# Pre-norm attention and expert kernel: a second, column-wise read of x, and a rearranged head

### What is the reference?

```python
x = x + attn(layernorm(x))       # the part around the change
    q  = (xn @ Wqa  @ Wqb ).reshape(b, s, 16, 8)
    kv = (xn @ Wkva @ Wkvb).reshape(b, s, 4, 8, 2)
    q, k = rope(q), rope(k)
    w  = softmax(where(causal, -inf, q k^T * 8**-0.5))
    out = (w v) @ Wout + bout
x = x + ffn(layernorm(x))        # 8 experts, top 2, wi / wo shared, LoRA per expert
```

### Which lines change?

x is also read from memory with features on the partitions, straight into `x_t`; the four transposes, their fillers and the two ScalarE copies are gone. The large weights are issued only when all three reads of x have landed. The first weights are centred by two ScalarE activations instead of three VectorE operations. Nine fillers in place of 8 + 1 + 1 stand ahead of the first product. On VectorE, one subtraction of the second half of the queries (`high_rest(1)`) moves ahead of the wait for the transposed keys.

```diff
             sp.dma_start(x_sb[:, 0:2, :], x[:, 0:2, :]).then_inc(x_in[0], 16)
             sp.dma_start(x_sb[:, 2:KT, :], x[:, 2:KT, :]).then_inc(x_in[1], 16)
+            sp.dma_start(x_t[:, :], x_rows).then_inc(xt_in, 16)
+            for arrived in (x_in[0], x_in[1], xt_in):
+                sp.wait_ge(arrived, 16)
             sp.dma_start(wbig[:, :], w_big).then_inc(big_in, 16)
...
-            for half in range(2):
-                act.wait_ge(xt_full, half + 1)
-                nc.scalar.activation(x_t[:, 2 * half * P:2 * (half + 1) * P], bank(half)[:, 0:2 * P], ACT.Copy).then_inc(xt_done, 1)
+            act.wait_ge(wa_in, 16)
+            nc.scalar.activation(wa_scaled[:, :], wa[:, 0:P], ACT.Identity, scale=-1.0 / E, accum_out=wa_mean[:, :]).then_inc(centring, 1)
+            act.wait_ge(centring, 1)
+            nc.scalar.activation(wa_centred[:, :], wa[:, 0:P], ACT.Identity, bias=wa_mean[:, 0:1]).then_inc(centring, 1)
...
             token_stats(0)
-            dve.wait_ge(wa_in, 16)
-            nc.vector.tensor_reduce(wa_sum[:, :], wa[:, 0:P], AX.X, ALU.add).then_inc(centring, 1)
-            dve.wait_ge(centring, 1)
-            nc.vector.tensor_scalar(wa_mean[:, :], wa_sum[:, :], -1.0 / E, None, ALU.mult).then_inc(centring, 1)
-            dve.wait_ge(centring, 2)
-            nc.vector.tensor_scalar(wa_centred[:, :], wa[:, 0:P], wa_mean[:, 0:1], None, ALU.add).then_inc(centring, 1)
             token_stats(1)
...
             high_part(1)
+            high_rest(1)
             dve.wait_ge(k_full, 1)
             for keys in (slice(0, S // 2), slice(S // 2, S)):
                 nc.vector.tensor_copy(k_t[:, 0, keys], bank(K_BANK).bitcast(BF16)[:, keys]).then_inc(k_copied, 1)
-            high_rest(1)
             mid_part(1)
...
-            keep_warm(8, HEAD_WARM)
-            pe.wait_ge(ident_done, 1)
-            for half in range(2):
-                pe.wait_ge(x_in[half], 16)
-                for i in range(2):
-                    last = nc.tensor.transpose(bank(half)[:, i * P:(i + 1) * P], x_sb[:, 2 * half + i, :], ident_f[:, :])
-                last.then_inc(xt_full, 1)
-                keep_warm(1, HEAD_WARM)
-
-            pe.wait_ge(centring, 3)
+            keep_warm(9, HEAD_WARM)
+            pe.wait_ge(centring, 2)
             nc.tensor.matmul(bank(6)[:, 0:2 * G * D], wa_centred[QL:QL + KVL, :], wa[QL:QL + KVL, P:P + 2 * G * D],
                              start=True, stop=True)
...
             keep_warm(2, HEAD_WARM)
-            pe.wait_ge(xt_done, 2)
+            pe.wait_ge(xt_in, 16)
             pe.wait_ge(wkv_done, 1)
...
+                "x_rows": np.ascontiguousarray(x[core // 2][key_of[core % 2].T.reshape(-1)].T), "tables": tables[core % 2]}
```

More of the change, by code:

```diff
@@ L90, in a_done, with bass_preln_attention_moe @@
     return a_place(name, g)[1] + A_READS.get((name, g), 1)
-def bass_preln_attention_moe(nc, x, w_a, w_big, rows, tables, y):
+def bass_preln_attention_moe(nc, x, x_rows, w_a, w_big, rows, tables, y):
     with ExitStack() as ctx:
@@ L102, in bass_preln_attention_moe @@
         wa = sb("wa", [QL + KVL, 2 * P])
-        wa_sum = sb("wa_sum", [QL + KVL, 1])
+        wa_scaled = sb("wa_scaled", [QL + KVL, P])
         wa_mean = sb("wa_mean", [QL + KVL, 1])
@@ L234, in bass_preln_attention_moe @@
         x_in = [sem("x_in0"), sem("x_in1")]
+        xt_in = sem("xt_in")
         wa_in, tab_in, big_in, row_in, y_out = sem("wa_in"), sem("tab_in"), sem("big_in"), sem("row_in"), sem("y_out")
@@ L242, in bass_preln_attention_moe @@
         bn1_done, stats1, eps1_done, rstd1_done = sem("bn1_done"), sem("stats1"), sem("eps1_done"), sem("rstd1_done")
-        xt_full, xt_done = sem("xt_full"), sem("xt_done")
         kv_full, q_full = sem("kv_full"), sem("q_full")
@@ L1124 @@
         query_of.append(query)
-    in_maps = [{**shared, "x": np.ascontiguousarray(x[core // 2][key_of[core % 2]]), "tables": tables[core % 2]}
+    in_maps = [{**shared, "x": np.ascontiguousarray(x[core // 2][key_of[core % 2]]),
+                "x_rows": np.ascontiguousarray(x[core // 2][key_of[core % 2].T.reshape(-1)].T), "tables": tables[core % 2]}
                for core in range(CORES)]
@@ L1129 @@
     args = [nc.dram_tensor(k, in_maps[0][k].shape, F32, kind="ExternalInput").ap()
-            for k in ("x", "w_a", "w_big", "rows", "tables")]
+            for k in ("x", "x_rows", "w_a", "w_big", "rows", "tables")]
     y = nc.dram_tensor("y", (P, QT, E), F32, kind="ExternalOutput").ap()
```

### Where does the old version spend its time?

One profiled execution on the slowest core, in us unless ns is written; L12 is line 12 of the kernel. 1 busy time (PEld: TensorE's weight loads), 2 busy tenths in 40 slices (PEclk: granted clock), 3 DMA queues, 4 the chain that ended last, 5 costly groups with the idle time before them and its releaser, 6 DMA issues.

```text
span 52.6 us, 1272 instructions; the slowest of 8 cores (51.8 to 52.6 us)
## 1 busy us (share of the span) xinstructions
PE 45.0 (86%) x486; PEld 28.0 (53%) x488; DVE 33.8 (64%) x110; ACT 26.1 (50%) x58; POOL 10.7 (20%) x38
## 2 busy tenths in 40 slices
PE   4999999998888855899999649978999889999910
PEld 2346467434655734565645425625486359889900
DVE  3149343796999999999609999000448787819240
ACT  0732220374995165875992995794113244780000
POOL 4981850043000470652400000000003100000000
PEclk9999999999999999999999999999999999999999
DMA  0397892000000000000000000000000000000003
GB/s 0 108 325 165 293 195 58 6 0 0 0 0 0 12 0 0 6 0 0 12 0 0 0 0 12 0 0 0 0 0 0 0 6 0 0 12 0 0 7 93
DMA packets 1126, 1.73 MB, mean 33 GB/s; under 512 B 128, under 2 KB 992, under 8 KB 1120
## 3 DMA queue, kind: packets, MB, share of 16 engines
q1 hardware_dynamic: 720, 1.39, 10.9%
q10 hardware_dynamic: 400, 0.26, 1.6%
HBM read 1.51 MB, written 0.13 MB: 31 GB/s over the span
## 4 chain that ended last, share of the span: by engine, by line
PE 56%; DVE 30%; ACT 5%; issue 4%; DVEq 1%; ACTq 0%
DVE neg_max L608 24%; PE ps L907 19%; PE ps L1052 7%; PE ps L889 5%; PE ps L1044 4%; ACT probs L406 4%; PE ps L1059 3%; PE ps L799 2%; PE ps L926 2%; PE ps L914 2%; PE ps L1028 1%; PE ps L1017 1%; PE ps L919 1%; PE ps L863 1%; PE ps L1037 1%
## 5 line engine op out<-in xcount | busy, mean ns | idle before, releaser
L608 DVE TENSOR_REDUCE neg_max<-ps 128x2 f32<-128x1024 f32 (+1 forms) x12 | 13.9, 1215 | 1.8 <-PE ps L851 1.8
L907 PE MATMUL ps<-const-bfloat16-1.0 128*128 128x512 bf16 x36 | 12.0, 450 | 1.0 <-PEq L1128 0.8
L406 ACT ACTIVATE probs<-ps 128x1024 f32<-128x1024 f32 (+1 forms) x12 | 10.0, 884 | 3.2 <-PE ps L874 3.2
L889 PE MATMUL ps<-probs,v_aug 128*32 128x256 f32 (+3 forms) x128 | 7.0, 309 | 0.3 <-ACT probs L406 0.3
L907 PEld LDWEIGHTS ps<-const-bfloat16-1.0 128*128 128x128 bf16 x38 | 4.0, 114 | 4.4 <-issue 2.6
L863 PE MATMUL ps<-q_max_t,k_t 64*128 64x256 bf16 (+3 forms) x64 | 4.2, 232 | 1.3 <-DVE neg_max L608 0.9
L846 PE MATMUL ps<-k_t,q_t 64*128 64x256 bf16 (+1 forms) x32 | 4.6, 328 | 0.5 <-DVE neg_max L608 0.4
L294 POOL TENSOR_TENSOR rstd<-ve,neg_half 128x4 f32<-128x4 f32 (+1 forms) x2 | 1.8, 902 | 16.0 <-DVE ve L693 14.6
L799 PE MATMUL ps<-ident_b,q_parts 128*128 128x128 bf16 x32 | 3.1, 220 | 1.5 <-ACT q_t L397 0.7
L889 PEld LDWEIGHTS ps<-probs,v_aug 128*32 128x32 f32 x128 | 2.7, 108 | 2.3 <-ACT probs L406 1.1
L1052 PE MATMUL ps<-u_t,wbig 128*128 128x256 f32 x16 | 3.8, 381 | 0.0
(11 more groups left out here) (149 smaller groups left out, 79.0 us busy)
## 6 DMA issues: line engine op xcount, KB each, us to landing
wbig<-w_big SPq DMA_DIRECT2D x1, 902.0 KB, 7.9
x_sb<-x SPq DMA_DIRECT2D x2, 128.0 KB, 2.9
row_sb<-rows SPq DMA_DIRECT2D x1, 132.0 KB, 7.8
wa<-w_a ACTq DMA_DIRECT2D x1, 96.0 KB, 2.8
tab<-tables ACTq DMA_DIRECT2D x1, 92.0 KB, 3.4
y<-y_sb SPq DMA_DIRECT2D x1, 64.0 KB, 1.6
y<-y_sb ACTq DMA_DIRECT2D x1, 64.0 KB, 1.6
```

Of the source, the lines that this page charges most:

```text
L406: nc.scalar.activation(probs[:, g % 2, :, BANK * k:BANK * k + n], score_banks("exp", g, k)[:, :, 0:n], ACT.Exp, scale=SCALE).then_inc(exp_ ...
L608: nc.vector.tensor_reduce(out, src, AX.X, ALU.max, negate=True).then_inc(max_read, 1)
L889: last = nc.tensor.matmul(pv_ps[32 * h:32 * h + 32, j * HALF:QN], v_aug[:, j, 2 * (g // 2) + i, g % 2, :], probs[:, g % 2, i, col:col + QN ...
L907: nc.tensor.matmul(bank(warm_bank)[:, 0:cols], ones, one_rows[:, 0:cols], start=True, stop=True)
```

### What were the times without the change?

| | |
|---|---|
| median of 3 runs | 54.53 us |
| the profiled execution | 54.52 us, of which the span shown is 52.6 us |
| spans of the 8 cores | 51.8 to 52.6 us |
| busy: TensorE, VectorE, ScalarE, GpSimd | 86%, 64%, 50%, 20% |
| fillers (L907) | 36 of them, 12.0 us |
| row maxima (L608) | 12 of them, 13.9 us |
| chain that ended last, by engine | TensorE 56%, VectorE 30%, ScalarE 5% |
| from issue to landing: w_a 96 KB, tables 92 KB | 2.8 us, 3.4 us |
| from issue to landing: each half of x, 128 KB | 2.9 us |
| granted TensorE clock, by the page | full in all slices |

### Did it help?

Run time went up by 3.9%.

The changed kernel takes 56.64 us (median of 4 runs, 56.57 to 56.86) against 54.52 us before (54.45 to 54.63). The ratio is 1.039, with a 95% interval of 1.036 to 1.043: it is slower by 2.1 us, where 1.2 us less was forecast.

The account below looks back on a forecast made before the run. The prediction took the head to be bound by TensorE's own program order. From 54.53 us, 1.25 saved at the first product, 0.15 given back to slow clock and 0.15 saved by the subtraction gave 53.28 us; 8 in 10 within 52.8 to 54.1.

Parts of the forecast that it names:

- The first product starts near 4.8 us: Head, TensorE: nine fillers end near 4.8 us, centred weights ready by 4.5 us, so the first product starts near 4.8 us.
- If the rise stays where it was, about 0.15 us is given back: Head, TensorE: with an unmoved clock rise, two fillers and part of the first products run slow, costing about 0.15 us.
- strongest rival: Head: clock rises late behind early narrow products; twelve fillers take 5.4 us, not 2.7; about 55.9 us; slower-by-over-0.3% chance 0.06.
- 1.25 us saved: Head, TensorE: the first product, which started at 6.06 us, starts near 4.8 us, saving 1.25 us.
- The shift should reach the end: Behind the first maximum: nothing is tied to an absolute time, so the shift should reach the end, at 53.28 us.
- The side paths hold: Head: x columns land near 5 us, rotary tables some 0.4 us earlier, large weights by 13 us, all ahead of use.
- The moved subtraction brings the first maximum forward by some 0.15 us: VectorE ahead of the key copy: the subtraction fills 0.47 us idle; first maximum some 0.15 us earlier, until its scores bind.

### Why was the prediction wrong?

The main cause: the change removes the work that stood between the first fillers (128x512 bf16 products of ones, "wide" work) and the first two real products, which are narrow f32 products, on 32 and 64 of 128 rows (a copy of this pair had weight loads running in 0.98 of its 1.32 us). These start at 4.8 us instead of 5.4 to 6.1, where a part of the cores still runs at the low clock level. In the profiled execution six of eight cores rose before the first of them or by its end and lost little; the other two did not, and stayed at 1.2 GHz until about 13.0 and 13.6 us, where every core in the profile of the kernel before had risen by 7 us. They span 54.5 and 54.8 us where the other six span 51.4 to 51.8, and the slowest of eight cores sets the time. With three fillers more ahead of the narrow products, and all else of the change kept, the kernel took 54.60 us and no core of ten launches was late. With narrow products of the same length in place of these three fillers it took 57.44 us, with two to five late cores in each launch. With the three fillers behind the narrow products it took 56.13 us, with three and four. And the kernel before, with nothing changed but the fillers behind its transposes left out, took 57.08 us.

Point by point:

- "The first product starts near 4.8 us." Right: 4.5 to 4.9 us in all eight cores. ScalarE's centring took 0.84 us in all, ready at 4.36 us in core 3.
- "If the rise stays where it was, about 0.15 us is given back." This is the step that failed. The rise of the clock was taken as an event that happens at its time whatever TensorE does. It depends on the work that the change removed. The prediction had named this way as its strongest rival, but gave any slowdown a chance of only 0.06, and at 55.9 us it priced the twelve fillers alone, with 2.7 us. The traces show more: against a core that rose in time, the first pair of products costs 0.4 us more, the two fillers behind it 0.4, the key and value products 0.5, the single filler 0.2, the query products 0.5, and the twelve fillers 1.55 us. That is 3.55 us, of which 3.3 us arrive at the first maximum. So 55.9 us came near the measured 56.64 us partly by luck: one term was too dear, and the others, 2.0 us together, stood at nothing. One late core of eight is enough; 10 of the 32 cores in four launches were late, and with such a share a launch of eight is rarely free of one (an estimate: about 1 in 20). The 0.15 us itself was too small even for a rise that stays: in core 4 before, it came near 6.7 us, behind the first product, and a pair and two fillers that start at 4.8 us and run slow until then take 2.04 us instead of the 1.58 us they took there, an estimate of 0.45 us.
- "1.25 us saved." Right for the one core it was read from, core 4, which had been the last to rise and started its product at 6.06 us. The other seven had started theirs at 5.36 to 5.81 us. In core 2, which rose in time in both profiles, the first maximum moved from 13.49 to 12.71 us, by 0.78 us, and the last store by 0.5 us, from 49.71 to 49.21 us. So even with the clock kept the sum was too large: the slowest core would have gone from 52.6 to about 51.8 us.
- "The shift should reach the end." Not all of it: some 0.3 us of the 0.78 in core 2 is lost behind the first maximum. The first four maxima take 4.01 us instead of 3.92, and 0.2 us is lost in the router stage, where the ScalarE copy of the low-rank factors starts later behind its predecessor than before (0.58 us after it instead of 0.37) and VectorE waits for it. Why, wasn't tested.
- "The side paths hold." Not the first of them. The second read of x was to land near 5 us; it took 3.9 us in core 3 and 4.6 to 5.0 us in the other seven, and in cores 4, 6 and 7 it landed at 6.2 to 6.3 us, where TensorE idled 0.51, 0.22 and 0.20 us for it. These cores had risen early; their projections start at 6.25 to 6.38 us, no earlier than in core 2, so the early rise gained them nothing. The rotary tables did come some 0.4 us earlier: they were complete at 7.53 us in core 2, where it was 7.93 before, and at 7.26 us in core 3, where it was 7.78; by core the shift ranged from 1.1 us earlier to 0.05 us later. In core 2 the rotation started at 7.56 us, right behind them and 0.2 us behind the end of its product; the chain still goes through the twelve fillers, so this cost nothing at the first maximum. The large weights landed near 10 us in core 3 and near 12 us in core 2, ahead of their first use at 15.5 us. Issued without the wait they slow the second read of x to 4.2 to 6.5 us, and the kernel took 57.3 us.
- "The moved subtraction brings the first maximum forward by some 0.15 us." Right: from the end of the key copy to the first maximum it was 0.79 us in core 2 and is 0.58 us, and now the scores bind.

Not settled: what it is in the narrow products that goes with a late rise, their f32 type, their few rows, their few columns or the weight loads between them. All four differ from a filler and no run parts them.

### What carries over to other kernels?

Before removing or shortening work at the start of TensorE's program, find in every core, from the duration of one repeated shape, when the clock rises, and ask what TensorE does until the latest of those moments. Narrow, load-bound products show as fully busy but don't do a filler's service; put wide work ahead of them until the slowest core has risen (here that took back the whole gain: 54.60 us against 54.52 before), and count the start of the first narrow product as tied to the clock, not to its operands. Where the time is the maximum over cores, judge a change by all cores' spans and several launches: here six faster cores hid behind two late ones, and the core that the page shows before is not a typical one.

### What did the runs show of the hardware?

- The same 1.3 us of fully busy TensorE, wide in one kernel and narrow in the other, gave no late core among 80 and 13 among 32. The Trainium skill, page "TensorE: Matmul & The Clock Gate", Part 1, calls the warm-up a budget of time and not a number of matmuls. Taken as busy time alone, that would have made these two kernels alike; they differ by 2.8 us (54.60 and 57.44 us), and the measurement decides.
- The granted clock in the page and in the stretches reads 1.00 at times when a filler takes 0.43 us, as it does when one takes 0.22 us. Ahead of the first rise only the durations tell the two levels apart. A later fall is recorded: with the large weights issued at once, one core had risen, idled 1.89 us and fell, and reads 0.50 from 8.5 to 15 us.
- The first rise came early or much later: ahead of 7 us, or at 10.0 to 10.3 us (with three more fillers behind the narrow products), or, by the durations of the twelve fillers, between about 12.7 and 13.6 us (an estimate). In the changed kernel's profile no core rose in between.
- The 256 KB read of the second copy of x took 3.9 to 5.0 us by core with the large weights held back, and 4.2 to 6.5 us with them right behind it.
- ScalarE's activation of 96x128 with an immediate scale took 0.31 us, the read of its accumulator 0.19, and the one with a per-row bias 0.40. An estimate from the rates in the Trainium skill, page "ScalarE: Activation LUTs", is 0.29 and 0.39 us for the two activations; the trace agrees.
